# Partial sums as 16-bit planes, turned by a DMA transpose instead of by TensorE

## What was changed

A row of partial sums is kept in DRAM as 1024 16-bit words, the 512 low halves of the f32 numbers and then the 512 high halves. ACT writes it so in the edge phase, and there the split of the weights moves ahead of the copies of the group. The carry phase joins the planes, adds in f32 and parts them again. In the layer, SyncE turns each gathered tile with one DMA transpose (SBUF to SBUF), and ACT joins the words into `aggT`, an f32 tile in SBUF that everything reads which read PSUM before. The gathered tile and the turned planes have one buffer each, `aggT` two. The four transposes on PE are gone.

```diff
+def as_words(ap):
+
+    return ap.bitcast(U16).rearrange("p (d h) -> p h d", h=2)
+
+
+def planes(ap):
+
+    return ap.rearrange("p (h d) -> p h d", h=2)
...
-        part = [m.sb(f"part{b}", [P, D]) for b in range(U)]
-        none = m.sb("none", [P, D])
+        part = [m.sb(f"part{b}", [P, 2 * D], U16) for b in range(U)]
+        none = m.sb("none", [P, 2 * D], U16)
...
             def step(g, k, h, ok):
-                for b in range(U):
-                    act.wait_ge(summed, g * U + b + 1)
-                    act.wait_ge(stored[b], 16 * g)
-                    act.copy(part[b][:, :], ps[b][:, :]).then_inc(copied, 1)
                 if 3 <= g < 3 + NPC:
                     n = g - 3
                     hi, _ = split_piece(c, n)
...
                     act.wait_ge(folded, 2 * CH)
                     act.wait_ge(w_low, n)
                     act.activation(hi, w[n][:, :, :], ACT.Copy, scale=factor(n)[:, :]).then_inc(w_high, 1)
+                for b in range(U):
+                    act.wait_ge(summed, g * U + b + 1)
+                    act.wait_ge(stored[b], 16 * g)
+                    act.copy(planes(part[b][:, :]), as_words(ps[b][:, :])).then_inc(copied, 1)
 
...
+            dve.wait_ge(ends_loaded, 16)
+            dve.tensor_copy(as_words(ends_f[:, :]), planes(ends[:, :])).then_inc(joined, 1)
             dve.wait_ge(spread_done, 1)
             dve.tensor_scalar(began[:, :], ps_wanted[:, :], c.run_on[:, :], None, ALU.is_equal).then_inc(v, 1)
+            dve.wait_ge(gathered, 16)
+            dve.tensor_copy(as_words(got_f[:, :]), planes(got[:, :])).then_inc(joined, 1)
+            dve.wait_ge(joined, 2)
             dve.wait_ge(carried, 1)
-            dve.wait_ge(gathered, 16)
-            dve.tensor_tensor(total[:, :], got[:, :], ps_carry[:, :], ALU.add).then_inc(summed, 1)
+            dve.tensor_tensor(total_f[:, :], got_f[:, :], ps_carry[:, :], ALU.add).then_inc(joined, 1)
+            dve.wait_ge(joined, 3)
+            dve.tensor_copy(planes(total[:, :]), as_words(total_f[:, :])).then_inc(summed, 1)
 
         @block.tensor
         def _(pe):
             pe.wait_ge(v, 3)
             pe.matmul(ps_wanted[:, :], c.ones[0:ET, 0:ET], spread[:, :], start=True, stop=True).then_inc(spread_done, 1)
             pe.wait_ge(v, 5)
-            pe.wait_ge(ends_loaded, 16)
-            pe.matmul(ps_carry[:, :], began[:, :], ends[:, :], start=True, stop=True).then_inc(carried, 1)
+            pe.wait_ge(joined, 1)
...
-        agg, xt = quarters(c.work[7])[0:2], quarters(c.work[7])[2:4]
+        aggT, xt = quarters(c.work[7])[0:2], quarters(c.work[7])[2:4]
+        agg, planesT = m.sb("agg", [P, 2 * D], U16), m.sb("planesT", [P, 2, CH, P], U16)
...
-        ps_agg = [m.ps(f"ps_agg{b}", [P, CH, P]) for b in range(2)]
...
-                pool.wait_ge(aggT_ready, past(t - 1))
+                pool.wait_ge(gathered, 16 * past(t - 1))
                 pool.tensor_copy(index[b][:, :], c.last_edge[:, bass.ds(t, 1)]).then_inc(index_ready, 1)
                 pool.wait_ge(index_ready, t + 1)
+                pool.wait_ge(agg_turned, 16 * t)
                 pool.nop(nofuse=True)
-                pool.indirect_dma_start(agg[b][:, :], None, part_dram,
-                                        bass.IndirectOffsetOnAxis(index[b][:, :], 0)).then_inc(gathered[b], 16)
+                pool.indirect_dma_start(agg[:, :], None, part_dram,
+                                        bass.IndirectOffsetOnAxis(index[b][:, :], 0)).then_inc(gathered, 16)
...
+            def turn_agg(t):
+                sp.wait_ge(gathered, 16 * (t + 1))
+                sp.nop(nofuse=True)
+                sp.wait_ge(aggT_ready, t)
+                sp.nop(nofuse=True)
+                sp.dma_start_transpose(planesT[:, :, :, :].rearrange("p h c n -> p (h c) n"), agg[:, :]).then_inc(agg_turned, 16)
+
             def step(i, k, r, ok):
                 b = r % 2
+                if ok(3):
+                    turn_agg(i + 3)
...
-            def agg_t(t, b, turn):
-                pe.wait_ge(gathered[b], 16 * (turn + 1))
-                pe.wait_ge(side_ready, past(2 * t - 2))
-                pe.wait_ge(z_ready, past(t - 1))
-                for ch in range(CH):
-                    g = pe.transpose(ps_agg[b][:, ch, :], agg[b][:, ch * P:(ch + 1) * P], c.ident[:, :])
-                g.then_inc(aggT_ready, 1)
...
+            def join(t, b):
+                act.wait_ge(agg_turned, 16 * (t + 1))
+                act.wait_ge(side_ready, past(2 * t - 2))
+                act.wait_ge(z_ready, past(t - 1))
+                act.copy(aggT[b].bitcast(U16).rearrange("p (c n h) -> p h c n", c=CH, h=2), planesT[:, :, :, :]).then_inc(aggT_ready, 1)
...
-                    done = act.activation(y[g][:, j, :], flat(ps_agg[b]), ACT.Abs, bias=c.mid[:, 2 * g + j:2 * g + j + 1], scale=20.0)
+                    done = act.activation(y[g][:, j, :], aggT[b], ACT.Abs, bias=c.mid[:, 2 * g + j:2 * g + j + 1], scale=20.0)
...
+                if ok(3):
+                    join(i + 3, q)
+
+            join(0, 0)
             steps(act, step)
...
-                        dve.scalar_tensor_tensor(zz[:, :], th[:, :], 1.0, flat(ps_agg[(b + 1) % 2]), ALU.add, ALU.mult).then_inc(z_ready, 1)
+                        dve.scalar_tensor_tensor(zz[:, :], th[:, :], 1.0, aggT[(b + 1) % 2], ALU.add, ALU.mult).then_inc(z_ready, 1)
...
-        part_dram = nc.dram_tensor("part_dram", [EP + P, D], F32, kind="Internal").ap()
+        part_dram = nc.dram_tensor("part_dram", [EP + P, 2 * D], U16, kind="Internal").ap()
```

More of the change, by code:

```diff
@@ L27 @@
 F32, BF16, F16 = mybir.dt.float32, mybir.dt.bfloat16, mybir.dt.float16
-I32, U32 = mybir.dt.int32, mybir.dt.uint32
+I32, U32, U16 = mybir.dt.int32, mybir.dt.uint32, mybir.dt.uint16
 ALU = mybir.AluOpType
@@ L570, in _ @@
                 dve.tensor_copy(c.sorted[:, :, :].rearrange("t j p -> t p j"), moved[:, :, :])
-def zeros_row(c):
-    return c.zrow[:, :]
 def softmax_phase(nc, m, c, row_dram, base_w, spline_w):
@@ L765, in _ @@
         def _(pool):
-            pool.memset(none[:, :], 0.0).then_inc(zeroed, 1)
+            pool.memset(none[:, :], 0).then_inc(zeroed, 1)
             pool.memset(mhalf[:, :], -0.5).then_inc(zeroed, 1)
@@ L927, in carry_phase @@
         spread, began = m.sb("spread", [ET, ET]), m.sb("began", [ET, ET])
-        ends, got, total = (m.sb(s, [ET, D]) for s in ("ends", "got", "total"))
+        ends, got, total = (m.sb(s, [ET, 2 * D], U16) for s in ("ends", "got", "total"))
+        ends_f, got_f, total_f, joined = m.sb("ends_f", [ET, D]), m.sb("got_f", [ET, D]), m.sb("total_f", [ET, D]), m.sem("joined")
         ps_wanted, ps_carry = m.ps("ps_wanted", [ET, ET]), m.ps("ps_carry", [ET, D])
@@ L967, in _ @@
             pe.wait_ge(v, 5)
-            pe.wait_ge(ends_loaded, 16)
-            pe.matmul(ps_carry[:, :], began[:, :], ends[:, :], start=True, stop=True).then_inc(carried, 1)
+            pe.wait_ge(joined, 1)
+            pe.matmul(ps_carry[:, :], began[:, :], ends_f[:, :], start=True, stop=True).then_inc(carried, 1)
         @block.gpsimd
@@ L1048, in layer_phase @@
         ps_pos = m.ps("ps_pos", [P, NEXP])
-        gathered, both_stored, meta_stored = swdge(c, 2), swdge(c, R), swdge(c, R)
+        gathered, both_stored, meta_stored = swdge(c, 1)[0], swdge(c, R), swdge(c, R)
+        agg_turned = m.sem("agg_turned")
         x_loaded, out_stored = (m.sem(s, 2) for s in ("x_loaded", "out_stored"))
@@ L1162, in step @@
                     sp.dma_start(row_of(out_t, i - 3), out0[q][:, :]).then_inc(out_stored[q], 16)
+            turn_agg(0)
             steps(sp, step)
@@ L1189, in step @@
                 b = r % 2
-                if ok(2):
-                    agg_t(i + 2, *slot2(k, r, 2))
                 for g in range(G):
@@ L1247, in sides @@
                 for j in range(2):
-                    done = act.activation(side[g][:, j, :], flat(ps_agg[b]), ACT.Sign, bias=c.mid[:, 2 * g + j:2 * g + j + 1], scale=20.0)
+                    done = act.activation(side[g][:, j, :], aggT[b], ACT.Sign, bias=c.mid[:, 2 * g + j:2 * g + j + 1], scale=20.0)
                 done.then_inc(side_ready, 1)
@@ L1277, in step @@
                         act.wait_ge(z_ready, i + 1)
-                        act.activation(th[:, :], flat(ps_agg[q]), ACT.Tanh, scale=0.5).then_inc(th_ready, 1)
+                        act.activation(th[:, :], aggT[q], ACT.Tanh, scale=0.5).then_inc(th_ready, 1)
                     if ok(1):
@@ L1694, in build @@
         c.ones, c.ident, c.tri, c.after = (m.sb(s, [P, P]) for s in ("ones", "ident", "tri", "after"))
-        c.swdge = m.sem("swdge", 1 + 2 + 2 + 2 + 4 + 4 + ST)
+        c.swdge = m.sem("swdge", 1 + 2 + 2 + 1 + 4 + 4 + ST)
         c.st = m.sb("st", [P, 2, NT])
@@ L1700, in build @@
         row_dram = nc.dram_tensor("row_dram", [ET, P], F32, kind="Internal").ap()
-        c.zrow = m.sb("zrow", [1, 3 * P])
         c.last_edge = m.sb("last_edge", [P, NT], U32)
@@ L1711, in _ @@
```

(1 more changed line is left out.)

## What the kernel has to compute

```python
edge_index = jnp.stack([src, dst])
x = x + gnn(layernorm(x), W, a, base_w, spline_w, edge_index)
x = x + ffn(layernorm(x)[None], switch_w, switch_b, expert_w, expert_b)[0]
# gnn:
e = leaky_relu(s[row] + t[col], 0.2)
att = softmax of e over the edges of one row
agg = segment_sum(att[:, None] * h[col], row)
out = silu(agg) @ base_w.T + einsum("nip,oip->no", b_splines(agg), spline_w)   # 8 splines for each feature
# ffn: softmax gate, the best of 16 experts, a capacity, y = x @ expert_w.T + expert_b
```

## Baseline

| what | before |
|---|---|
| median of 3 runs | 2831.38 us (2825.34 to 2832.46) |
| the profiled execution, its time / its span | 2828.59 us / 2826.8 us |
| PE, DVE, ACT, POOL busy, share of the span | 89%, 79%, 49%, 34% |
| 700 to 2250 us (layer): PE, DVE, ACT busy | 1550.00, 1293.64, 935.00 us |
| 460 to 500 us (edges): PE, DVE, ACT busy; share of the DMA engines | 24.52, 35.25, 17.99 us; 0.80 |
| first product of the layer | at 587.75 us |
| DMA transpose of `hT`, 128 x 1024 f16: SyncE's issue / to landing | 1.23 us / 2.8 us |

### Its profile

The page is one execution under the profiler, slowest core; times in us unless marked ns, Lnnn a source line. Parts: engine busy times, 40 slices in busy tenths (PEclk is TensorE's granted clock), DMA queues, the critical chain, the costliest instruction groups (busy, mean ns, idle before and its releaser), DMA issues. The chain is left out here.

```text
span 2826.8 us, 43753 instructions
## 1 busy us (share of the span) xinstructions
PE 2522.8 (89%) x12401; PEld 1263.4 (45%) x12401; DVE 2231.1 (79%) x4866; ACT 1375.2 (49%) x2117; POOL 974.0 (34%) x1067
## 2 busy tenths in 40 slices
PE   8787156579999999999999999999999999939997
PEld 7766022234444444444444444444444444414443
DVE  6787298677888888888888888888888888638885
ACT  4422224366666655666555555566666655301110
POOL 5647376312222223223222223222232322214444
PEclk6579567789999999999999999999999999969999
DMA  7899667511222122222222211111111111159997
GB/s 292 324 284 243 244 230 270 203 30 42 68 64 68 61 64 67 67 67 67 67 67 63 62 60 60 58 52 51 55 54 54 50 49 52 52 169 309 284 288 196
DMA packets 319435, 346.68 MB, mean 123 GB/s; under 512 B 213577, under 2 KB 214097, under 8 KB 317968
## 3 DMA queue, kind: packets, MB, share of 16 engines
q1 hardware_dynamic: 280336, 254.82, 31.0%
q0 software_dynamic: 39040, 91.19, 10.0%
HBM read 158.34 MB, written 164.16 MB: 114 GB/s over the span
## 5 line engine op out<-in xcount | busy, mean ns | idle before, releaser
L1183 PE MATMUL l_ps_out<-weights,l_f_hi 128*128 128x512 f16 x5056 | 1505.2, 379 | 0.0
L1183 PE MATMUL l_ps_out<-weights,l_f_lo 128*128 128x512 f16 x2528 | 959.0, 379 | 0.0
L1183 PEld LDWEIGHTS l_ps_out<-weights,l_f_hi 128*128 128x128 f16 x5056 | 489.1, 98 | 562.4 <-issue 1.4
L1234 ACT ACTIVATE work<-l_ps_agg,g_mid 128x512 f32<-128x512 f32 x316 | 201.1, 695 | 570.8 <-PE l_ps_agg L1175 570.8
L1127 POOL DMA_INDIRECT slot_dram<-work,l_place x79 | 82.0, 1038 | 1042.3 <-DVE l_place L1384 994.1
L1183 PEld LDWEIGHTS l_ps_out<-weights,l_f_lo 128*128 128x128 f16 x2528 | 247.3, 98 | 298.8 <-issue 0.8
L1592 PE MATMUL x_ps_y<-x_w_hi,x_hT 128*128 128x512 f16 x768 | 238.2, 382 | 23.6 <-issue 9.8
L1260 ACT CAST l_f_hi<-work 128x1024 f16<-128x1024 f32 x158 | 166.8, 1055 | 156.4 <-DVE work L1312 156.4
L1317 DVE TENSOR_TENSOR l_f_lo<-work,l_f_hi 128x1024 f16<-128x1024 f32 x158 | 192.6, 1219 | 16.9 <-ACT l_f_hi L1260 16.9
L1248 ACT ACTIVATE l_side<-l_ps_agg,g_mid 128x512 f16<-128x512 f32 x316 | 202.3, 707 | 0.0
L874 PE MATMUL e_ps<-e_normal,e_weight 128*128 128x512 f32 x196 | 114.2, 746 | 97.4 <-issue 70.0
(11 more groups left out here) (299 smaller groups left out, 3991.6 us busy)
## 6 DMA issues: line engine op xcount, KB each, us to landing
slot_dram<-s_cleared SPq DMA_DIRECT2D x5, 6144.0 KB
part_dram<-e_part SPq DMA_DIRECT2D x98, 256.0 KB, 4.7
x_x<-slot_dram SPq DMA_DIRECT2D x96, 256.0 KB, 4.3
n_x<-in_x SPq DMA_DIRECT2D x80, 256.0 KB, 6.9
work<-in_x SPq DMA_DIRECT2D x79, 256.0 KB, 2.7
out<-weights SPq DMA_DIRECT2D x79, 256.0 KB
slot_dram<-n_cleared SPq DMA_DIRECT2D x72, 256.0 KB, 5.7
g_expert_w<-in_expert_w SPq DMA_DIRECT2D x16, 1024.0 KB, 6.9
```

Source lines behind the costliest of these rows:

```text
L1183: mm = pe.matmul(ps_out[b][:, :], lhs[b][:, f, cols], split_rows(c, rhs, ch, f), start=first and f == fs[0] and ch == 0 and part == 0, sto ...
L1234: done = act.activation(y[g][:, j, :], flat(ps_agg[b]), ACT.Abs, bias=c.mid[:, 2 * g + j:2 * g + j + 1], scale=20.0)
```

## On the chip

Run time went down by 0.87%.

| | before | after |
|---|---|---|
| median, the runs on one chip | 2831.92 us (2825.34 to 2836.72, 4 runs) | 2806.09 us (2804.88 to 2811.16, 4 runs) |
| ratio, 95% interval | | 0.9913 [0.9897, 0.9929] |
| span of the profiled execution | 2826.8 us | 2804.8 us |

A forecast was written before the change was run, and what follows sets the result against it. PE, busy for all of 600 us in mid-layer, was taken to set the time. The sum was 2831 - 35 - 9 + 2 + 2 + 6 = 2797 us, range 2782 to 2816 us.

The forecast's parts named there:

- 79 x 0.44 = 35 us: In the layer: removing four f32 transposes per tile from PE saves 0.44 us on each of 79 tiles, 35 us.
- What took their place: In the layer's loop: a DMA transpose of about 2.8 us and an ACT copy of about 1.1 us, both hidden.
- the strongest way to a slower kernel: Layer: single-buffer chain or SyncE's wait order delays ACT; PE waits 1 us per tile, 79 us more; slower has 0.06.
- The step that failed: Edge phase: splitting weights ahead of the copies removes DVE's 10.3 us wait; 9 us gain counted over nine pieces.
- The term for the layer's start: Layer's start: DMA transpose and join ahead of first features, then a second gather held by the single buffer, add 6 us.
- The carry phase: Carry phase: three plane copies on DVE, two of them serial, add 2 us.
- the 2 us for the wide copies behind the last group: Edge phase: copies growing from 585 ns to about 1.1 us are hidden, except about 2 us behind the last group.
- its two terms: Edge phase: 9 us gained by moving the weights' split, 2 us lost to wider copies behind the last group.

## Review

### Why the prediction was right in its direction and range, and wrong in three of its terms

**The main cause.** The kernel is faster because four f32 transposes of each tile left TensorE, which is busy all the time in the layer. In the trace of before they held it for 0.44 us of a step of 24 us. The prediction took 79 x 0.44 = 35 us off; from the first to the last product the layer went from 1895.1 to 1861.7 us, 33.4 us less. That is 76 x 0.44: the first three tiles had been turned ahead of the first product. With four transposes put back on TensorE that nobody reads or waits for, and all else as changed, it took 1894.7 us. That also rules out that the gain came from ScalarE's freedom from TensorE: before, ScalarE waited up to 7.3 us at each step for the transposes, but TensorE was busy for all of 1200 to 1800 us even so, and that wait cost nothing.

**What took their place was hidden, as forecast.** The DMA transpose landed in 3.1 us (2.8 us was forecast from its sibling), ScalarE's join took 1.33 us (forecast 1.1 us), and ScalarE never stood idle for it between 1200 and 1800 us. In one step the transpose was issued at 1206.28 us and the join began at 1217.76 us. The single buffer for the gathered tile, which the prediction named as the strongest way to a slower kernel, did no harm in the loop. ScalarE's busy time rose from 363 to 414 us of 600.

**The step that failed: that moving the split ahead of the copies would turn VectorE's wait into 9 us of gain in the edge phase.** The wait went, and the phase became 3.6 us longer (183.9 to 187.5 us), as VectorE's waits in it did (16.9 to 20.5 us). In the time in which VectorE had waited, GpSimd had done its small operation on the variances in 0.28 us. Now VectorE's low-part operation of 2.35 us is under way when GpSimd's begins, and that one takes 1.78 us, until 0.1 us behind VectorE's end; the reciprocal root follows it, and VectorE waits 1.75 us for that. A wait of VectorE for ScalarE was exchanged for one for GpSimd. With the new order alone in the kernel before, copies unchanged, the phase took 187.6 us. The wider copies (1.02 us for 0.585 us) alone are what the new order hides: with them and the old order it took 191.2 us, since VectorE then waited 2.41 us for the split. The prediction read the wait as idle time and no more. The chain from the variances over GpSimd to the normalizing had 1.3 us to spare before (`rstd` was ready at 459.08 us and used at 460.34 us), enough for most of the gain had GpSimd's operation kept its 0.28 us; the 1.5 us by which it grew used them up. The trace of the kernel before held the warning: in an early group GpSimd's operation came 0.67 us behind the start of another VectorE operation with two inputs in SBUF, and took 1.73 us, until 0.1 us behind VectorE's end.

That GpSimd's operation waits for VectorE's agrees with the Trainium skill, "SBUF — State Buffer", section "Who interferes with whom": a VectorE instruction with two SBUF inputs and a GpSimd instruction that reads SBUF contend, over ports that the two engines share and hold by an exclusive lock. VectorE's operation here has two such inputs (the weights and their high parts), and the traces show the end of one at the end of the other, 472.17 and 472.06 us. They show it for a GpSimd operation that comes second, and not the other way round: before, VectorE's operation began at 458.07 us, while GpSimd's reciprocal root ran (457.57 to 459.08 us), and took its 2.35 us all the same.

**The term for the layer's start was too large.** 6 us were forecast for DMA transpose and join ahead of the first features; from the layer's first instruction to its first product it became 1.2 us longer. The first low parts were in fact ready 4.6 us later (19.5 to 24.1 us after that instruction). But before, TensorE took its first product only 3.6 us after they were ready, since in its order the transposes of the third tile stood ahead, and these waited for ScalarE. With them gone it began 0.14 us after.

**The carry phase was sized right**: it grew by 1.95 us where 2 us were forecast. VectorE's copies of 0.74 and 0.69 us in series make most of it, and VectorE could take the gathered rows 0.4 us later than before. And of the 2 us for the wide copies behind the last group 0.6 us were found.

**A term that was not in the sum.** From the experts' first product to the end the kernel takes 302 to 310 us in five profiles with the change and 295 to 297 us in three without, though the change leaves every instruction there as it was; between the profiles of the two kernels it is 294.8 and 301.9 us, 7.1 us more. TensorE waits longer for rows turned on their way from DRAM: 15.4 us in 240 us of a second profile of the changed kernel, 6.0 us in the kernel before. It is not the chance of one execution, as that second profile had 304.0 us. Two explanations were tried and fell: with the experts' tiles at their former places it still took 304.3 us, and 79 more DMA transposes in the layer of the kernel before left it at 295.8 us. It is not settled.

So the forecast of 34 us less met 25.8 us (22.0 us between the two profiles): the edge phase came out 11 us above its two terms and the experts 7 us above the sum, and the layer gave 1.6 us less than its term, against 5 us too many at the layer's start and 3 us less ahead of the edges. The result of 2806.09 us lies in the stated range of 2782 to 2816 us partly by luck: without the last two, which have nothing to do with the others, it would have been about 2814 us.

### What to carry to other kernels

Work taken off an engine that is busy for all of a long loop is worth its start-to-start time there, whoever waited for it; look for such work first, and pay for it on engines with room. Before a wait is counted as a gain, look at what the other engines do while it lasts: an operation of theirs may fit in it that would be held up without it. The same pair of operations may already meet elsewhere in the trace, as it did here. Where VectorE and GpSimd meet in a loop, read the duration of GpSimd's small operations as well as the waits: one that grows from 0.28 to 1.78 us is a wait that no view of the waits shows.

### What the runs showed of the hardware

- GpSimd's addition on 128x7 numbers took 0.28 us beside an idle VectorE and 1.78 us when a VectorE operation with two SBUF inputs had begun 0.7 us earlier, with f32 copies on ScalarE as with 16-bit ones. Its reciprocal root on as many numbers took 1.51 us, and 3.51 us when such a VectorE operation (2.29 us) had begun 0.16 us earlier.
- ScalarE copied 128x1024 16-bit words from PSUM, parted into planes, in 1.02 us, and joined as many from SBUF in 1.33 us; VectorE took 0.69 to 0.74 us for 98x1024.
- The expert phase, in which the DMA engines' share reads 1.11 to 1.15, ran 302 to 310 us in the five profiles with the change and 295 to 297 us in the three without, without an instruction of it changed. Over 260 us of it the DMA engines moved 284 GB/s in the changed kernel's second profile and 292 GB/s before. The cause is open.
